# New stage orders on five engines and four piece buffers in a one-core decoder layer

### What is the reference?

```python
def attn(x):                      # 16 heads of 16
    qkv = layernorm(x) * ln_w + ln_b
    q, k, v = split(qkv @ qkv_w.T + qkv_b)
    q, k = q / max(norm(q), 1e-12), k / max(norm(k), 1e-12)
    return x + softmax(q @ k.T * 4) @ v @ out_w.T + out_b
def xattn(x, c):                  # scores masked: causal, padding
    return softmax(mask((x @ Wq.T) @ (c @ Wk.T).T / 4)) @ (c @ Wv.T) @ Wo.T
def ffn(x):
    w, sel = top_k(softmax(x @ gate_w.T), 2); w = w / sum(w)
    y = sum over the two chosen e of w_e * (gelu(x @ W1[e] + b1[e]) @ W2[e] + b2[e])
    return y + gelu(x @ sW1 + sb1) @ sW2 + sb2
x = layernorm(x + attn(x))
x = layernorm(x + xattn(x, ctx))
return layernorm(x + ffn(x))
```

### What was edited?

`w_piece` and its semaphores grow from two to `SPLITS` (4). The pieces of the maxima are loaded four ahead; a piece to be split has the buffer of its number within the pair, and its successor, of the next pair, is loaded when the low half has been made. `w_split` keeps two buffers. The `ORDER` of SyncE, GpSimd, ScalarE, VectorE and TensorE is replaced; the stages themselves stay as they were.

```diff
@@ -131,7 +131,7 @@
         bias_parts = sb("bias_parts", [P, BATCH, SEQ], BF16)
         ident_bf = sb("ident_bf", [P, P], BF16)
-        w_piece = [sb(f"w_piece{k}", [P, MAX_COLS]) for k in range(2)]
+        w_piece = [sb(f"w_piece{q}", [P, MAX_COLS]) for q in range(SPLITS)]
         w_split = [sb(f"w_split{k}", [P, PARTS, SPLIT_COLS], F16) for k in range(2)]
         b1_max = sb("b1_max", [P, EXPERTS + 1, HC])
         piece_max = sb("piece_max", [P, MAX_PIECES])
@@ -278,7 +278,7 @@
         minus_half_set, table_in = sem("minus_half_set"), sem("table_in")
         mask_in, bias_set = sem("mask_in"), sem("bias_set")
-        piece_in = [sem(f"piece_in{k}") for k in range(2)]
+        piece_in = [sem(f"piece_in{q}") for q in range(SPLITS)]
         max_taken, own_max_ready, max_stored, max_loaded, scale_ready = map(
             sem, ("max_taken", "own_max_ready", "max_stored", "max_loaded", "scale_ready"))
         w_high_ready = [sem(f"w_high_ready{q}") for q in range(SPLITS)]
@@ -487,10 +487,10 @@
             def load_max_piece(k):
                 half, at = divmod(k * MAX_COLS, W_COLS)
-                sp.dma_start(w_piece[k % 2][:, :], weights_of(half)[:, at:at + MAX_COLS]).then_inc(piece_in[k % 2], 16)
+                sp.dma_start(w_piece[k % SPLITS][:, :], weights_of(half)[:, at:at + MAX_COLS]).then_inc(piece_in[k % SPLITS], 16)
             def load_split_piece(i, q):
-                sp.dma_start(w_piece[q % 2][:, 0:SPLIT_COLS], weights_of(q % 2)[:, split_cols(i, q)]).then_inc(piece_in[q % 2], 16)
+                sp.dma_start(w_piece[q][:, 0:SPLIT_COLS], weights_of(q % 2)[:, split_cols(i, q)]).then_inc(piece_in[q], 16)
             load_x(0, 0)
             for to, of in NORM_LOADS:
@@ -504,8 +504,8 @@
                 sp.dma_start(to[:], of).then_inc(later_in, 16)
             sp.dma_start(mask_i, mask.partition_broadcast(P)).then_inc(mask_in, 16)
             load_c(1, 1)
-            load_max_piece(0)
-            load_max_piece(1)
+            for k in range(SPLITS):
+                load_max_piece(k)
             def load_resident(g):
                 sp.dma_start(resident_tiles(GROUP * g, GROUP)[:, :, 0:DIM], tiles_of(x2_dram, GROUP * g)).then_inc(tiles_in[g], 16)
@@ -550,19 +550,17 @@
                             sp.dma_start(xs_dram[bass.ds(CLEARED * i - CLEARED * SPLIT_FROM, CLEARED)].rearrange("n p d -> p n d"),
                                          empty[:, :].unsqueeze(1).broadcast_to([P, CLEARED, ROW])).then_inc(xs_cleared, 16)
                         sp.dma_start(w_parts[q % 2][:, :, cols], w_split[q % 2][:, :, :]).then_inc(split_stored[q % 2], 16)
-                        if q < 2:
-                            load_split_piece(i, q + 2)
-                        elif not last:
-                            load_split_piece(i + 1, q - 2)
+                        if not last:
+                            load_split_piece(i + 1, q)
                 elif isinstance(i, int) and i < SPLIT_FROM:
                     p = slot_of(what, s)
                     k = max_piece(i, p)
                     if k is not None:
                         sp.wait_ge(max_taken, k + 1)
-                        if k + 2 < MAX_PIECES:
-                            load_max_piece(k + 2)
+                        if k + SPLITS < MAX_PIECES:
+                            load_max_piece(k + SPLITS)
                         else:
-                            load_split_piece(SPLIT_FROM, k % 2)
+                            load_split_piece(SPLIT_FROM, k % SPLITS)
                     if (i, p) == EXCHANGE:
                         sp.wait_ge(own_max_ready, 1)
@@ -570,8 +568,8 @@
                         sp.wait_ge(max_stored, 16)
                         sp.dma_start(all_max[:, :, :], max_dram.partition_broadcast(P)).then_inc(max_loaded, 16)
-            ORDER = (("piece0", 0), ("piece1", 0), ("x2", 4), ("piece2", 0), ("piece3", 0), ("context", 2), ("x", 0),
-                     ("piece4", 0), ("weights1", 0), ("piece5", 0), ("weights0", 0), ("piece6", 0))
+            ORDER = (("piece0", 0), ("weights1", 1), ("piece1", 0), ("weights0", 0), ("piece2", 0), ("x2", 4), ("piece3", 0),
+                     ("piece4", 0), ("context", 2), ("piece5", 0), ("x", 0), ("piece6", 0))
             in_order(sp, ORDER, stage_of, PEEL)
             for s in range(2):
                 sp.wait_ge(x2_stored[s], 16 * PAIRS)
@@ -741,8 +739,8 @@
                 elif what == "cross out":
                     rstd(mv3[s], rstd3[s], rstd3_ready, mv3_ready, r)
-            ORDER = (("cross out", 4), ("self norms", 1), ("self out", 2), ("self twice", 0), ("self rstd", -1),
-                     ("cross x1", 3))
+            ORDER = (("self rstd", 0), ("cross out", 4), ("self norms", 1), ("self out", 2), ("self twice", 0),
+                     ("cross x1", 2))
             in_order(pool, ORDER, stage_of, PEEL)
@@ -897,10 +895,10 @@
                 k, now = q % 2, split_count(i, q)
                 if isinstance(i, int) and q == 0:
                     act.wait_ge(scale_ready, 1)
-                if not (isinstance(i, int) and q < 2):
+                if not (isinstance(i, int) and i == SPLIT_FROM and q < 2):
                     act.wait_ge(split_stored[k], 16 * now)
-                act.wait_ge(piece_in[k], 16 * (MAX_PIECES // 2) + 16 * now + 16)
-                act.activation(w_split[k][:, HIGH, :], w_piece[k][:, 0:SPLIT_COLS], ACT.Copy, scale=scale[:, k:k + 1]
+                act.wait_ge(piece_in[q], 16 * (MAX_PIECES // SPLITS) + (16 * (i - SPLIT_FROM) + 16))
+                act.activation(w_split[k][:, HIGH, :], w_piece[q][:, 0:SPLIT_COLS], ACT.Copy, scale=scale[:, k:k + 1]
                                ).then_inc(w_high_ready[q], 1)
             def stage_of(what, i, s, r, again):
@@ -912,10 +910,10 @@
                 else:
                     weights_stage(what, i, s)
-            ORDER = (("cross o_T", 4), ("self sums", 2), ("cross q", 3), ("weights1", 0), ("weights0", 0), ("cross x2_T", 4),
+            ORDER = (("self units_T", 2), ("cross sums", 4), ("weights0", 0), ("cross v", 3), ("self exp1", 2),
+                     ("cross o_T", 4), ("self exp0", 2), ("self sums", 2), ("cross q", 3), ("weights1", 0), ("cross x2_T", 4),
                      ("self o_T", 2), ("cross exp1", 3), ("cross exp0", 3), ("cross probs1", 3), ("self x1_T", 2),
-                     ("cross probs0", 3), ("self units_T", 1), ("cross sums", 3), ("self rows_T", 0), ("cross v", 2),
-                     ("self exp1", 1), ("self exp0", 1))
+                     ("self rows_T", 0), ("cross probs0", 3))
             in_order(act, ORDER, stage_of, PEEL)
             for k in range(2):
@@ -1159,8 +1157,8 @@
                     mask_scores()
                 k = max_piece(i, p)
                 if k is not None:
-                    dve.wait_ge(piece_in[k % 2], 16 * (k // 2) + 16)
-                    greatest(piece_max[:, k:k + 1], w_piece[k % 2][:, :]).then_inc(max_taken, 1)
+                    dve.wait_ge(piece_in[k % SPLITS], 16 * (k // SPLITS) + 16)
+                    greatest(piece_max[:, k:k + 1], w_piece[k % SPLITS][:, :]).then_inc(max_taken, 1)
                 if (i, p) == OWN_MAX:
                     dve.drain()
                     dve.wait_ge(later_in, 16 * len(LATER_LOADS))
@@ -1177,7 +1175,7 @@
                 q = piece_of(what, s)
                 k = q % 2
                 dve.wait_ge(w_high_ready[q], i - SPLIT_FROM + 1)
-                dve.scalar_tensor_tensor(out=w_split[k][:, LOW, :], in0=w_piece[k][:, 0:SPLIT_COLS], scalar=scale[:, k:k + 1],
+                dve.scalar_tensor_tensor(out=w_split[k][:, LOW, :], in0=w_piece[q][:, 0:SPLIT_COLS], scalar=scale[:, k:k + 1],
                                          in1=w_split[k][:, HIGH, :], op0=ALU.mult, op1=ALU.subtract).then_inc(w_low_ready[q], 1)
             def stage_of(what, i, s, r, again):
@@ -1191,12 +1189,12 @@
                 else:
                     piece_stage(what, i, s)
-            ORDER = (("piece0", 0), ("cross out", 4), ("self sums_T", 2), ("piece1", 0), ("cross norm", 4),
-                     ("cross scores1", 3), ("cross scores0", 3), ("piece2", 0), ("cross gate", 4), ("self v", 1),
-                     ("self out", 2), ("piece3", 0), ("self units", 1), ("self norm", 2), ("self xhat", 0),
-                     ("cross probs1", 3), ("self units_T", 1), ("piece4", 0), ("cross probs0", 3), ("cross k", 2),
-                     ("weights1", 0), ("piece5", 0), ("self row", -1), ("cross sums_T", 3), ("weights0", 0), ("piece6", 0),
-                     ("self qk", 0), ("self squares", 0))
+            ORDER = (("self row", 0), ("weights1", 1), ("piece0", 0), ("cross sums_T", 4), ("self qk", 1), ("weights0", 0),
+                     ("piece1", 0), ("self squares", 1), ("piece2", 0), ("cross out", 4), ("self sums_T", 2),
+                     ("cross norm", 4), ("piece3", 0), ("self xhat", 0), ("cross scores1", 3), ("self v", 1),
```

(12 more changed lines are left out.)

### What does the profiler show before the change?

The page is one execution under the profiler, slowest core; times in us unless marked ns, Lnnn a source line. Parts: engine busy times, 40 slices in busy tenths (PEclk is TensorE's granted clock), DMA queues, the critical chain, the costliest instruction groups (busy, mean ns, idle before and its releaser), DMA issues.

```text
span 1366.2 us, 32669 instructions
## 1 busy us (share of the span) xinstructions
PE 1178.0 (86%) x11092; PEld 966.4 (71%) x11093; DVE 956.7 (70%) x2101; ACT 675.2 (49%) x1578; POOL 464.2 (34%) x432
## 2 busy tenths in 40 slices
PE   4587788999999999998759989999999999989860
PEld 2466666777767777676548978899999999877640
DVE  3899777888887888877477655666666666545766
ACT  1254566676666666676433434444444444443322
POOL 4334354445544554444017720211111112111222
PEclk9899999999999999999979999999999999999985
DMA  5566334433444334431358941111111111102447
GB/s 193 161 190 171 96 94 132 135 105 104 132 135 135 110 119 133 138 115 52 121 178 299 319 145 44 47 48 46 46 48 49 49 44 47 44 26 70 134 140 229
DMA packets 99480, 157.86 MB, mean 116 GB/s; under 512 B 9421, under 2 KB 78798, under 8 KB 99152
## 3 DMA queue, kind: packets, MB, share of 16 engines
q1 hardware_dynamic: 88528, 123.27, 29.3%
q10 hardware_dynamic: 4352, 16.78, 3.8%
q0 software_dynamic: 6528, 16.86, 3.4%
HBM read 99.05 MB, written 58.86 MB: 116 GB/s over the span
## 4 chain that ended last, share of the span: by engine, by line
PE 48%; issue 18%; DVE 10%; POOL 9%; DMA 7%; ACT 3%; POOLq 2%; DVEq 2%; SPq 1%; ACTq 0%
PE up_psum L1682 18%; PE down_psum L1689 18%; DMA w_piece<-W 6%; POOL qk_rn L721 5%; PE ps_self L1493 2%; PE ps_scores L1522 2%; PE ps_scores L1605 2%; PE ps_cross L1502 2%; PE ps_cross L1493 2%; PE xT_psum L1662 2%; DVE piece_max L1152 1%; PE ps_self L1487 1%; POOL rstd L714 1%; DVE qk L1041 1%; POOLq L814 1%
## 5 line engine op out<-in xcount | busy, mean ns | idle before, releaser
L949 ACT ACTIVATE hid<-up_psum,b_now,unscale 128x256 f32<-128x256 f32 (+1 forms) x448 | 219.9, 546 | 351.9 <-PE up_psum L1682 318.5
L1682 PE MATMUL up_psum<-xsT,w_all 128*128 128x256 f16 (+1 forms) x1920 | 241.3, 264 | 10.4 <-issue 8.9
L1689 PE MATMUL down_psum<-w_all,hid_parts 128*128 x1728 | 237.8, 274 | 0.1
L1682 PEld LDWEIGHTS up_psum<-xsT,w_all 128*128 x1920 | 177.4, 99 | 31.6 <-issue 12.1
L803 POOL DMA_INDIRECT y_dram<-ys,row_of x72 | 72.3, 1005 | 373.2 <-DVE ys L1420 366.0
L1219 DVE TENSOR_SCALAR hid_parts<-hid,scale 128x512 f16<-128x512 f32 x208 | 103.2, 496 | 125.2 <-ACT hid L949 124.9
L1689 PEld LDWEIGHTS down_psum<-w_all,hid_parts 128*128 128x128 f16 x1728 | 167.7, 98 | 20.9 <-issue 0.3
L721 POOL TENSOR_TENSOR qk_rn<-qk_ss,minus_half 128x32 f32<-128x32 f32 x32 | 175.6, 5488 | 14.7 <-DVE qk_ss L1069 14.7
L714 POOL TENSOR_TENSOR rstd<-mv,minus_half 128x1 f32<-128x1 f32 x96 | 57.5, 599 | 337.6 <-DVE mv L1017 337.5
L1221 DVE SCALAR_TENSOR_TENSOR hid_parts<-hid,scale,hid_parts 128x512 f16<-128x512 f32 x208 | 158.6, 763 | 15.7
L1689 PE MATMUL down_psum<-w_sh,hid_parts 128*128 128x256 f16 x768 | 113.1, 289 | 27.5 <-DVE hid_parts L1221 13.8
(11 more groups left out here) (209 smaller groups left out, 1980.1 us busy)
## 6 DMA issues: line engine op xcount, KB each, us to landing
w_piece<-W SPq DMA_DIRECT2D x36, 512.0 KB, 3.9
w_piece<-W SPq DMA_DIRECT2D x48, 384.0 KB, 3.8
w_parts<-w_split SPq DMA_DIRECT2D x48, 384.0 KB, 3.1
w_all<-w_parts ACTq DMA_DIRECT2D x16, 1024.0 KB, 8.6
xs_dram<-empty SPq DMA_DIRECT2D x12, 774.0 KB, 5.3
xs<-xs_dram SPq DMA_DIRECT2D x36, 258.0 KB, 2.7
y_in<-y_dram SPq DMA_DIRECT2D x16, 512.0 KB, 6.3
x_in<-x SPq DMA_DIRECT2D x32, 128.0 KB, 2.1
```

Of the source, the lines that this page charges most:

```text
L949: a = act.activation(hid[b % 2][:, at, rows], up_psum[:, b, at * ROWS_OF:(at + 1) * ROWS_OF][:, rows], ACT.Gelu, bias=b1_now[par][:, t, m: ...
L1682: t = pe.matmul(up_psum[:, b, at + h * n:at + (h + 1) * n], w1_of(one, a, c, m), xsT[par][:, x, c, h * n:(h + 1) * n], start=(k == 0), sto ...
L1689: d = pe.matmul(down_psum[t][:, 0:DIM], hid_parts[par][:, h, m, t * P:(t + 1) * P], w2_of(e[t] if isinstance(e, list) else e, a, m), start ...
```

### What were the times without the change?

| | |
|---|---|
| device time, median of 3 | 1368.98 us (1366.56 to 1370.37) |
| the profiled execution | 1367.95 us, span 1366.2 us |
| granted TensorE clock, mean | 0.959 |
| busy: TensorE, VectorE, ScalarE, GpSimd | 1178.0, 956.7, 675.2, 464.2 us |
| last gate logits of the attention part | 688.0 us from the start of the span |

### What happened to the run time?

The edit cost 3.0% of the run time.

The changed kernel takes 1410.78 us (1408.17 to 1412.34) against 1367.77 us for the kernel before in the same rounds: a ratio of 1.030, 95% interval 1.028 to 1.033. It is slower.

A forecast was written before the change was run, and what follows sets the result against it. The attention part was taken as bound by TensorE. Gains of 10.3 + 5 + 2, about 17 us, less 4 us for new waits, gave about 13 us: 1355 us expected, 8 times in 10 between 1341 and 1368.

The forecast's parts named there:

- ScalarE's 48.2 us of waits for pieces: Mid-loop, 23 waits of ScalarE for expert weight pieces; loads issued earlier with four buffers should remove them almost entirely.
- 10.3 for TensorE's wait for x2T: Attention loop: x2T stands directly behind the pieces in ScalarE's order, so TensorE's whole 10.3 us wait should go.
- 5 for transposed probabilities: Attention loop: perhaps a third of TensorE's 15.9 us wait for ScalarE's copies should go, counted as 5 us.
- give 2 us: Attention loop: the new orders may take a few us of TensorE's 8.0 us wait for VectorE's normalised rows, counted as 2.
- cost 4 us: Attention part: 4 us taken off the gain of about 17 us for waits that the new orders bring.
- TensorE is busy 46.70 of 50 us: Mid-loop slice of the attention part: TensorE was said to bound the kernel, while VectorE, ScalarE and GpSimd have room.
- the rest of 3.30 us: TensorE's idle time per 50 us slice, all the change can win there: some 30 us from 200 to 650 us.
- the other side: Slower case: some 28 half-steps each lose 0.3 us more than loads give back, about 1377 us; slower by over 0.3%: 0.13.
- the low half of a piece coming later on VectorE: Slower case: the low half comes a half-step later on VectorE while the split result still has two buffers; no separate size.
- The changed place of the self scores: Slower case: q, x2T and the self scores change their places in the orders; no separate size.

### Why was the prediction wrong?

**Main cause.** The kernel became slower because the new orders lengthen a ring of stages that runs through four engines, and not because of the buffers. In each half-step the reciprocal roots on GpSimd release VectorE's scaling of queries and keys; by waits and by the engines' orders these hold TensorE's transposes, the copies of transposed probabilities on ScalarE and VectorE, the cross-attention's sums on TensorE, ScalarE's exponentials of the self-attention scores, the self-attention's sums, and so the next roots. With four buffers and all old orders the kernel takes 1353.8 us and a half-step 18.61 us (median); with the new orders on top it takes 1410.8 us and a half-step 20.72 us. Putting four stages back to their old places, and leaving all else of the new orders, those of SyncE and GpSimd too, brings 1353.3 us. The four are: TensorE's projection of queries and keys behind the self scores, so that it runs while ScalarE takes the exponentials (1395.1 us with this alone put back); ScalarE's copy of transposed probabilities ahead of the copies of hT, the transposed input of that projection (1395.8 us alone, 1382.8 us with the first); ScalarE's second exponential directly behind the first (1367.5 us with three); and VectorE's copy of probabilities ahead of k_diag, the keys masked by head, and of the last maximum in the half-step (1353.3 us with four). Put back in this order they take 0.77, 0.52, 0.56 and 0.25 us out of their parts of the ring. The third adds 0.11 us in another part, so the half-step falls to 18.71 us: 2.01 of the 2.11 us lost.

**How it adds up.** In the profiles the last split of a piece starts 484.2 us after the first in the changed kernel and 437.9 us after it with the four put back; the first split itself starts at 172.3 and 162.2 us. So 46.3 us were lost in the loop and 10.1 us ahead of it, 56.4 us of the 56.5 between the two spans (1407.7 and 1351.2 us). Of the 10.1 us, 6.6 came back with VectorE's copy, which was also moved ahead of a maximum; what they are due to was not tried apart. The 0.10 us a half-step that are left against the old orders were not traced to a stage either.

**Right: the buffers.** The prediction held that ScalarE's 48.2 us of waits for pieces would go, and its terms for them came to about 15 us, 10.3 for TensorE's wait for x2T (the transposed input of the gate) and 5 for transposed probabilities. Buffers alone took the kernel from 1369.2 to 1353.8 us, 15.4 us. The wait for x2T fell from 10.3 to 1.2 us.

**Partly wrong: where that gain comes from.** It was said that a third of TensorE's 15.9 us for transposed probabilities would go too. It stayed at 15.2 us with buffers alone, so that the sum came near the measured gain is in part luck. And half of ScalarE's waits came back at another place, 24.1 us for the stores of split pieces. They did not lengthen the median half-step: from the roots to the cross sums it takes 8.85 us with buffers alone, and as much with the four stages put back, where those waits are gone.

**Wrong: the step that failed.** The prediction took the new orders for other positions in the queues that give 2 us and cost 4 us, and gave no reason for the 4. They cost 57.0 us (1410.8 less 1353.8, from two rounds in which the kernel before took 1367.8 and 1369.2 us). The 2 us did not come as forecast: TensorE's wait for VectorE's normalised rows fell from 8.0 to 0.2 us, but the one for the scaled queries and keys grew from 2.7 to 9.8. "TensorE is busy 46.70 of 50 us" was taken for a limit within which a change of order can only win. But the rest of 3.30 us was small in part because TensorE's long projection lay beside ScalarE's exponentials. The trace of before shows this, both starting at 322.42 us:

```profile
322.42 1.95 ACT L854 ACTIVATE E<-ps_scores 128x1024 f32<-128x1024 f32 x2
322.42 1.89 PE L1493 MATMUL ps_self<-w_qkv,hT 128*128 128x512 f32 x4
```

TensorE's wait for the exponentials was 0.2 us in 450. In the changed kernel it was 22.5 us, and TensorE was busy 43.12 of 50 us.

**Wrong: the other side.** The strongest way to a slower kernel was put at 0.3 us a half-step, net of what the loads give back, and 1377 us, with the low half of a piece coming later on VectorE as the first reason. That did not happen: the first low half started 3.3 us after its high half and the last 11.2 us, where it had been 11.7 and 11.6 us before, and no engine of the changed kernel waited for a piece or for the store of one. The changed place of the self scores was named too, and it is one of the four, but without a price of its own. Net, the median half-step grew from 19.00 to 20.72 us, by 1.72 us, nearly six times as much.

**The rule behind it.** In the traces a ready input doesn't help a stage that stands behind another on its engine: in the changed kernel the self scores were there for both exponentials at 341.42 us, and still ScalarE did the copy of o2T, the cross-attention's transposed output, between them. The Trainium skill, "PSUM — Partial Sum Buffer", section "Engine vs sequencer instructions", says that the queues of ScalarE, VectorE and GpSimd are strictly first in, first out, and that TensorE's matmuls start and complete in program order; for ScalarE the trace agrees, with the second exponential starting at 342.67 us, behind o2T at 342.40.

### What carries over to other kernels?

A new order is costed by following the ring: find the stages of one step that wait for one another across engines, take their starts from the timeline, and ask for each moved stage whether it now stands inside the ring or beside it. A stage that fills one engine's time while another works on the ring is worth its place even though no wait shows it. In the stretch of the splits 1 us more in the ring cost about 23 us here, once for each half-step (46.3 us for 2.01). When a change mixes buffers and orders, run the buffers with the old orders: here that one run, at 1353.8 us, parted a gain of 15 us from a loss of 57.

### What was not expected of the hardware?

The same power of a 128x1 tile on GpSimd took 0.55 us in one place and 1.26 us in another. The timeline of the changed kernel, and then of the one with four buffers and the old orders (start us, us, engine, line, output and inputs, idle time before and what ended it):

```profile
357.74 1.01 DVE L1178 SCALAR_TENSOR_TENSOR w_split<-w_piece,scale,w_split 128x768 f16<-128x768 f32 x1
357.90 1.26 POOL L712 TENSOR_TENSOR rstd<-mv,minus_half 128x1 f32<-128x1 f32 x1 [1.28 <-DVE mv L1015]
```

```profile
349.65 1.01 DVE L1178 SCALAR_TENSOR_TENSOR w_split<-w_piece,scale,w_split 128x768 f16<-128x768 f32 x1
...
351.57 0.55 POOL L712 TENSOR_TENSOR rstd<-mv,minus_half 128x1 f32<-128x1 f32 x1 [3.10 <-DVE mv L1015]
```

Where it starts during VectorE's low half of a piece, it ends 0.41 us after that (359.16 against 358.75 us); where VectorE had long finished, it takes 0.55 us. In the changed kernel this happened 23 times, and each time the root took 1.25 to 1.33 us; with buffers alone no root starts during a low half. The Trainium skill, "SBUF — State Buffer", section "🎯 Summary: rules for kernel authors", says that when a VectorE operation has two inputs in SBUF and a GpSimd operation reads SBUF, the one that comes second is blocked until the first has finished. The trace agrees where GpSimd comes second. Where VectorE came second behind such a root, it was not held up: 24 times in the changed kernel the product of qk and its roots, both in SBUF, started while a root was running, and it took 0.69 us, against 0.68 us with GpSimd idle. Once, at 20.76 us, it started behind a GpSimd sum of 128x256 and took 1.09 us.

```profile
332.68 0.55 POOL L712 TENSOR_TENSOR rstd<-mv,minus_half 128x1 f32<-128x1 f32 x1
332.74 0.69 DVE L1039 TENSOR_TENSOR qk<-qk,qk_rn 128x512 f32<-128x512 f32 x1 [0.33 <-POOL qk_rn L719]
```

None of this was tried by a run of its own, and the delayed root, of the next row's layer norm, isn't one of the stages of the ring above.
